# An iterated grouped convolution on eight cores: a channel total finished by GpSimd, its sum moved behind another convolution, copies kept in pairs

## The chip, the cores and the metric

The kernel runs on all 8 cores of one Trainium2 chip. Each core computes one image of the batch of eight, with nothing exchanged between cores. The metric is device time in microseconds of the slowest core. Before the change the median of three runs is 918.88 us (918.48 to 921.03).

## What is computed

The input x is (8, 96, 56, 56). A layer normalisation over channels and a relu give a non-negative image, which is divided by its channel sum. Then 25 iterations of a multiplicative update run, with 3x3 convolutions in 4 groups of 24 channels. Cut to what matters:

```python
def body(i, h):
    recon = conv_transpose2d(h, w, padding, groups)
    ratio = x / (recon + EPS)
    h = h * conv2d(ratio, w, padding, groups)
    h = h / (h.sum(axis=1, keepdims=True) + EPS)
    return h
h = lax.fori_loop(0, 25, body, h0)
x = x_in + h
```

After the loop, y = x_in + h goes through a layer normalisation, a two-layer network with a gelu (96 to 384 to 96) and a residual addition. The sum in the fourth line of the body runs over all 96 channels of a pixel: it is the channel total that the change is about.

## The kernel before, in words

**Layout.** The 128 partitions are four blocks of 32, one for each of four image rows (row modulo 4), and a block holds the 24 channels of a group, padded to 32. The free axes are group g (0 to 3), slot (14 rows of four) and column. The slots are cut in two strips, A (7 slots) and B (7, or 8 for the reconstruction), so a plane, which is a strip and a group, has 392 or 448 elements per partition. Each plane has its own PSUM bank. Two copies of h and of the ratio r exist, one shifted by two rows: h_even and h_odd, r_even and r_odd. TensorE runs pairs of matmuls on the two halves of its columns, one reading the even copy, one the odd. h is kept as a float16 high part and a float16 low part, so the transposed convolution of a plane is nine steps: six on the high part (`transposed_high`) and three on the low part (`transposed_low`). The convolution of the ratio (`conv`) is in float32, three steps; each float32 matmul shows as two records.

**One iteration, engine by engine.** Every engine's order is written out by hand, and semaphores join the engines. TensorE: strip B's channel sum of the iteration before, the transposed convolutions of A and then of B, `conv` of B0, of A0 to A3, strip A's channel sum, `conv` of B1, B2, B3. ScalarE: ln and exp of each reconstructed plane give the seed of a reciprocal (`recon_log`, `recon_exp`), the shifted copies of B's ratio (`copy_ratio`), the seeds of the two channel totals (`sum_seed`, L589 and L592), and high parts of h (`high_part`, L670, and for planes A0 and A3 the shifted copies too, L676 and L680). VectorE: a Newton step and the ratio (L883, L889), the product of h with the convolution (`product`, L897), the channel inverse in two dependent steps (`channel_inverse`, L904 and L907), the normalisation (`normalise`, L910), and the shifted copies of the other high parts (`shift_down`, L916, and `shift_up`, L920). GpSimd: the products of seed and x (L355), two partial sums over the groups for each strip (`partial_sum`, L363 and L366), and the low parts (`low_part`, L371, a subtraction). SyncE issues DMAs: the shifted copies of A's ratio (L294, L295) and of the low parts (L300, L301).

**The channel sum.** GpSimd adds planes 0 and 1 and then plane 2 of a strip into usum. `channel_sum` on TensorE (L463 to L471) waits for that, multiplies usum with a matrix of minus ones (L466: two matmuls, four records), waits for the product of plane 3 and adds that plane in the same way (L470: four more records). So a strip's sum is eight records. ScalarE takes the seed of its reciprocal from PSUM; VectorE refines it in two steps and multiplies the four planes by it.

**The end of VectorE's iteration,** which the change reorders: product A3, the first inverse step of A, product B1, the second step, normalise A0, product B2, normalise A1 and A2, product B3, then shift_down A1, normalise A3, shift_up A1, shift_down A2, the inverse of B, shift_up A2, normalise B0 and the rest of B. TensorE's `transposed_high` of a plane waits for its shift_up. In the last iteration the inverse of A is not split by a product; the normalised planes and y follow at once, and TensorE takes y's mean (L405) between convolutions B2 and B3.

Of the kernel before, what the change touches and what calls it, by code (L numbers as in the profile page):

```python
# [50 lines left out]
def build_nnmf_block(nc, x_shifted, x_phases, w_taps, ln_params, w1, b1, w2, b2, out):  # L51
# [17 lines left out]
    with ExitStack() as ctx:  # L69
# [3 lines left out]
        def sem(name):  # L73
            return ctx.enter_context(nc.semaphore(name))
# [85 lines left out]
        def h_slots(s):  # L160
            return slice(H_CUT[s], H_CUT[s + 1])
# [70 lines left out]
        lo_shifted = plane_sems("lo_shifted")  # L232
        part_done = [sem("part_done_a"), sem("part_done_b")]
        chan_done = [sem("chan_done_a"), sem("chan_done_b")]
        log_done = sem("log_done")
        norm_seed_ready = sem("norm_seed_ready")
        norm_step = sem("norm_step")
# [99 lines left out]
        @block.gpsimd  # L337
        def _(pool):
            pool.memset(wt_t[:, :, :, :, :, :].bitcast(f32), 0.0)
            pool.memset(wt_c[:, :, :, :, :], 0.0).then_inc(wt_cleared, 1)  # L340
            for n, eps in enumerate(GUARDS):
                last = pool.memset(guard[:, n:n + 1], eps)
            last.then_inc(guard_set, 1)

            even, odd = (t[:, :, :, :, :].bitcast(f32) for t in (h_even, h_odd))
            inner = slice(1, 1 + W // 2)
            for g in range(GROUPS):
                pool.memset(even[:, g, 0, 0:SLOTS, inner], h_fill_pair)
                last = pool.memset(odd[:, g, 0, 1:SLOTS, inner], h_fill_pair)
            last.then_inc(h_filled, 1)  # L350
            def xseed_step(it, s, g):
                if it == 0:
                    pool.wait_ge(x_ready[s], g + 1)
                pool.wait_ge(seed_ready[s], nth(it, g))
                pool.tensor_tensor(seed_plane(xseed, g, s), xn_plane(s, g), seed_plane(seed, g, s), ALU.mult)\  # L355
                    .then_inc(xseed_ready[s], 1)

            def partial_sum(it, s, g):
                strip = usum[:, h_slots(s), :]
                pool.wait_ge(u_ready[s], nth(it, g))  # L360
                if g == 1:
                    pool.wait_ge(u_ready[s], nth(it, 0))
                    pool.tensor_tensor(strip, h_plane(s, 0), h_plane(s, 1), ALU.add).then_inc(part_done[s], 1)  # L363
                else:
                    pool.wait_ge(part_done[s], it * 2 + 1)
                    pool.tensor_tensor(strip, strip, h_plane(s, 2), ALU.add).then_inc(part_done[s], 1)  # L366

            def low_part(it, s, g):
                high, low = (h_even[:, g, part, h_slots(s), 2:2 + W] for part in range(2))
                pool.wait_ge(hi_ready[s], nth(it, g))  # L370
                pool.tensor_tensor(low, h_plane(s, g), high, ALU.subtract).then_inc(lo_ready[s], 1)  # L371

            for it in range(N_ITER):
                xseed_step(it, A, 0)
                xseed_step(it, B, 0)
                xseed_step(it, A, 1)
                if it == 0:
                    xseed_step(it, B, 1)
                    xseed_step(it, A, 2)
                else:  # L380
                    xseed_step(it, A, 2)
                    xseed_step(it, B, 1)
                xseed_step(it, A, 3)
                xseed_step(it, B, 2)
                xseed_step(it, B, 3)
                partial_sum(it, A, 1)
                partial_sum(it, A, 2)
                partial_sum(it, B, 1)
                partial_sum(it, B, 2)
                if it < LAST:  # L390
                    for s in range(STRIPS):
                        for g in range(GROUPS):
                            low_part(it, s, g)

        @block.tensor
        def _(pe):
# [53 lines left out]
            def conv(it, s, g):  # L450
                pe.wait_ge(r_by_act, nth(it, g))
                if s == A:
                    pe.wait_ge(r_by_dma[g], (it + 1) * SHIFT_DMA)
                a, e = H_CUT[s], H_CUT[s + 1]
                dst = conv_bank(s, g)
                for kx in range(3):
                    for tile, src in ((0, r_even), (64, r_odd)):
                        last = pe.matmul(dst[tile:tile + 64], wt_c[:, g, kx, :, :].rearrange("p a b -> p (a b)"),  # L458
                                         src[:, g, a:e, kx:kx + W],
                                         start=kx == 0, stop=kx == 2, skip_group_check=True)  # L460
                last.then_inc(conv_done[s], 1)

            def channel_sum(it, s):  # L463
                pe.wait_ge(part_done[s], (it + 1) * 2)
                for tile in (0, 64):
                    pe.matmul(channel_bank(s)[tile:tile + 64], negones[:, tile:tile + 64], usum[:, h_slots(s), :],  # L466
                              start=True, stop=False, skip_group_check=True)
                pe.wait_ge(u_ready[s], nth(it, GROUPS - 1))
                for tile in (0, 64):
                    last = pe.matmul(channel_bank(s)[tile:tile + 64], negones[:, tile:tile + 64],  # L470
                                     h_plane(s, GROUPS - 1), start=False, stop=True, skip_group_check=True)  # L471
                last.then_inc(chan_done[s], 1)
# [42 lines left out]
            for it in range(N_ITER):  # L515
                if it > 0:
                    channel_sum(it - 1, B)
                    transposed_high(it, A, 0)
                    transposed_high(it, A, 1)
                    transposed_low(it, A, 0)  # L520
                    transposed_high(it, A, 2)
                    transposed_low(it, A, 1)
                    transposed_high(it, A, 3)
                    transposed_low(it, A, 2)
                    transposed_low(it, A, 3)
                    for g in range(GROUPS):
                        transposed_high(it, B, g)
                        transposed_low(it, B, g)
                conv(it, B, 0)
                for g in range(GROUPS):  # L530
                    conv(it, A, g)
                channel_sum(it, A)
                conv(it, B, 1)
                conv(it, B, 2)
                if it == LAST:
                    y_mean(A)
                conv(it, B, 3)
# [212 lines left out]
        def _(dve):  # L750
# [141 lines left out]
            def product(it, s, g):  # L892
                dve.wait_ge(conv_done[s], nth(it, g))
                if it == 0:
                    dve.tensor_scalar(h_plane(s, g), conv_bank(s, g), h_fill, None, ALU.mult).then_inc(u_ready[s], 1)
                else:
                    dve.tensor_tensor(h_plane(s, g), h_plane(s, g), conv_bank(s, g), ALU.mult)\  # L897
                        .then_inc(u_ready[s], 1)

            def channel_inverse(it, s, between=None):  # L900

                total, seed_of_it = channel_bank(s), norm_strip(norm, s, h_size(s))
                dve.wait_ge(norm_seed_ready, norm_seed_rank(it, s) + 1)
                step(dve.scalar_tensor_tensor(total, total, -EPS * H_SCALE, seed_of_it, ALU.add, ALU.mult))  # L904
                if between:
                    between()
                step(dve.scalar_tensor_tensor(total, total, 2.0, seed_of_it, ALU.add, ALU.mult))  # L907

            def normalise(it, s, g):
# [22 lines left out]
            for it in range(N_ITER):  # L932
# [34 lines left out]
                if it == LAST:  # L967
                    channel_inverse(it, A)
                else:
                    channel_inverse(it, A, between=lambda: product(it, B, 1))  # L970
                    normalise(it, A, 0)
                    product(it, B, 2)
                    normalise(it, A, 1)
                    normalise(it, A, 2)
                    product(it, B, 3)
                    shift_down(it, A, 1)
                    normalise(it, A, 3)
                    shift_up(it, A, 1)
                    shift_down(it, A, 2)
                    channel_inverse(it, B)  # L980
                    shift_up(it, A, 2)
                    normalise(it, B, 0)
                    normalise(it, B, 1)
                    normalise(it, B, 2)
                    shift_high(it, B, 0)
                    normalise(it, B, 3)
                    shift_high(it, B, 1)
                    shift_high(it, B, 2)
# [69 lines left out]
```

## Time and profile before

| | |
|---|---|
| median of 3 runs | 918.88 us (918.48 to 921.03) |
| the profiled execution's own time | 918.56 us |
| its span, slowest core | 916.8 us (all cores 911.7 to 916.8) |
| TensorE matmul busy | 879.0 us, 96% of the span |
| VectorE busy | 670.4 us, 73% |
| ScalarE busy | 563.0 us, 61% |
| GpSimd busy | 486.6 us, 53% |
| granted TensorE clock, mean | 0.988 |

The profile is one execution of one core. Times are in microseconds from the start of the span. PE is TensorE's matmul, PEld its weight load, DVE is VectorE, ACT is ScalarE, POOL is GpSimd and SP is SyncE; a q behind the name is the engine's instruction queue. The form ps<-usum,negones names what is written and what is read, L466 the line. A row that ends in x4 has joined four like instructions. Brackets give the time for which the engine was idle just ahead of the row, and who ended it. The ends of matmuls are modelled.

### The profile page before, as it was taken

To read this page: it belongs to the slowest core of one execution; us is meant where nothing else is said; L and a number is where in the kernel's file an instruction comes from. 1 tells how busy PE (TensorE), PEld (TensorE's weight loads), DVE (VectorE), ACT (ScalarE), POOL (GpSimd) and SP (SyncE) were. 2 spreads that over 40 slices of the span, in tenths; PEclk is the share of its full clock that TensorE was granted. 3 is DMA by queue.
4 is the path that set the end of the run, shared out by engine and by line. 5 is a ranking of instruction groups with operands and counts; after the bars stand their busy time and mean duration, and the time that the engine had idled before them with its cause. 6 is when DMAs were issued, how large, how long until landed. Compare 5 with 4: busy or idle time off the path is not lost.

```text
span 916.8 us, 17280 instructions; the slowest of 8 cores (911.7 to 916.8 us)
## 1 busy us (share of the span) xinstructions
PE 879.0 (96%) x6636; PEld 420.2 (46%) x6636; DVE 670.4 (73%) x1303; ACT 563.0 (61%) x1064; POOL 486.6 (53%) x512
## 2 busy tenths in 40 slices
PE   7779999999999999999999999999999999999688
PEld 4434445444544544544454454445445445444234
DVE  6868768767877876877787787778778768777731
ACT  3738567556756856765675675567568557656252
POOL 2237556556655755655675565566557556556000
PEclk9989999999999999999999999999999999999898
DMA  4032113112212211211221121122122112112142
GB/s 114 11 95 72 33 42 73 43 35 67 56 38 54 71 35 41 72 48 41 59 60 40 47 72 39 43 64 56 37 54 72 35 39 73 48 38 61 70 151 77
DMA packets 58627, 52.14 MB, mean 57 GB/s; under 512 B 16208, under 2 KB 58288, under 8 KB 58416
## 3 DMA queue, kind: packets, MB, share of 16 engines
q1 hardware_dynamic: 52320, 48.32, 20.7%
q10 hardware_dynamic: 6224, 2.71, 1.2%
q8 instruction: 52, 0.85, 0.4%
q14 instruction: 31, 0.25, 0.1%
HBM read 6.63 MB, written 4.42 MB: 12 GB/s over the span
## 4 chain that ended last, share of the span: by engine, by line
PE 80%; ACT 5%; DMA 5%; DVE 5%; POOL 2%; issue 2%; SPq 1%; POOLq 0%; DVEq 0%
PE ps L458 41%; PE ps L419 26%; PE ps L470 4%; PE ps L466 3%; PE ps L405 3%; DMA h_odd<-h_even 3%; ACT norm L589 2%; ACT norm L592 1%; DVE ps L907 1%; DVE ps L904 1%; PE ps L572 1%; DMA xn<-in_x_shifted_dram 1%; POOL h_even L371 1%; PE ps L557 1%; DMA n_scratch<-xn 1%
## 5 line engine op out<-in xcount | busy, mean ns | idle before, releaser
L458 PE MATMUL ps<-r_even,wt_c 128*64 128x392 f32 x1200 | 406.4, 494 | 5.6 <-ACT r_odd L660 3.7
L458 PE MATMUL ps<-r_odd,wt_c 128*64 128x392 f32 x1200 | 406.4, 494 | 0.0
L419 PE MATMUL ps<-h_odd,wt_t 128*64 128x392 f16 (+1 forms) x1728 | 326.0, 345 | 6.0 <-DMA h_odd<-h_even 3.6
L419 PE MATMUL ps<-h_even,wt_t 128*64 128x392 f16 (+1 forms) x1728 | 326.0, 345 | 0.0
L355 POOL TENSOR_TENSOR xseed<-xn,seed 128x392 f32<-128x392 f32 (+1 forms) x200 | 214.7, 1090 | 102.9 <-ACT seed L650 92.2
L458 PEld LDWEIGHTS ps<-r_even,wt_c 128*64 128x64 f32 x1200 | 162.1, 136 | 217.3 <-issue 192.1
L419 PEld LDWEIGHTS ps<-h_odd,wt_t 128*64 128x64 f16 x1728 | 183.9, 109 | 143.4 <-DVE h_odd L920 16.4
L371 POOL TENSOR_TENSOR h_even<-h,h_even 128x392 f16<-128x392 f32 x192 | 167.5, 888 | 70.4 <-ACT h_even L670 69.8
L419 PEld LDWEIGHTS ps<-h_even,wt_t 128*64 128x64 f16 x1728 | 183.9, 109 | 0.2
L458 PEld LDWEIGHTS ps<-r_odd,wt_c 128*64 128x64 f32 x1200 | 161.9, 136 | 12.6 <-issue 12.5
L897 DVE TENSOR_TENSOR h<-h,ps 128x392 f32<-128x392 f32 x192 | 105.3, 559 | 84.9 <-PE ps L458 84.8
L889 DVE SCALAR_TENSOR_TENSOR r_even<-ps,xseed 128x392 f32<-128x392 f32 x200 | 117.0, 595 | 35.1 <-POOL xseed L355 31.7
L363 POOL TENSOR_TENSOR usum<-h 128x392 f32<-128x392 f32 x50 | 50.8, 1016 | 155.3 <-DVE h L897 147.6
L670 ACT ACTIVATE h_even<-h 128x392 f16<-128x392 f32 x192 | 96.0, 525 | 47.1 <-DVE h L910 46.3
L589 ACT ACTIVATE norm<-ps,guard 128x392 f32<-128x392 f32 (+1 forms) x56 | 33.0, 590 | 140.2 <-PE ps L470 129.6
L644 ACT ACTIVATE seed<-ps,guard 128x392 f32<-128x392 f32 (+1 forms) x200 | 117.8, 600 | 1.6
L883 DVE SCALAR_TENSOR_TENSOR ps<-ps,seed 128x392 f32<-128x392 f32 x200 | 114.6, 595 | 0.8
L650 ACT ACTIVATE seed<-seed 128x392 f32<-128x392 f32 (+1 forms) x200 | 107.9, 551 | 4.8
L910 DVE SCALAR_TENSOR_TENSOR h<-h,ps 128x392 f32<-128x392 f32 x200 | 105.3, 558 | 2.7
L659 ACT ACTIVATE r_odd<-r_even 64x392 f32<-64x392 f32 x100 | 53.1, 531 | 40.7 <-DVE r_even L889 39.4
L366 POOL TENSOR_TENSOR usum<-usum,h 128x392 f32<-128x392 f32 x50 | 50.8, 1017 | 40.0 <-DVE h L897 36.6
L904 DVE SCALAR_TENSOR_TENSOR ps<-ps,norm 128x392 f32<-128x392 f32 x50 | 28.7, 574 | 55.6 <-ACT norm L592 54.1
(77 smaller groups left out, 644.5 us busy)
## 6 DMA issues: line engine op xcount, KB each, us to landing
h_odd<-h_even SPq DMA_DIRECT2D x384, 52.5 KB, 2.0
r_odd<-r_even SPq DMA_DIRECT2D x100, 101.5 KB, 2.1
r_odd<-r_even SPq DMA_DIRECT2D x100, 87.0 KB, 2.2
x_res<-in_x_phases_dram SPq DMA_DIRECT2D x1, 1568.0 KB, 6.8
y_scratch<-h SPq DMA_DIRECT2D x2, 784.0 KB, 7.6
n_scratch<-xn SPq DMA_DIRECT2D x2, 784.0 KB, 5.1
m_n<-n_scratch SPq DMA_DIRECT2D x8, 147.0 KB
m_y<-y_scratch SPq DMA_DIRECT2D x8, 147.0 KB
```

What stands on the lines that cost most here:

```text
L355: pool.tensor_tensor(seed_plane(xseed, g, s), xn_plane(s, g), seed_plane(seed, g, s), ALU.mult)\
L371: pool.tensor_tensor(low, h_plane(s, g), high, ALU.subtract).then_inc(lo_ready[s], 1)
L419: last = pe.matmul(dst[tile:tile + 64], wt_t[:, w_part, g, kx, :, :] .rearrange("p a b -> p (a b)"), src[:, g, h_part, a:e, col:col + W], ...
L458: last = pe.matmul(dst[tile:tile + 64], wt_c[:, g, kx, :, :].rearrange("p a b -> p (a b)"), src[:, g, a:e, kx:kx + W], start=kx == 0, stop ...
L644: act.activation(seed_plane(seed, g, s), recon_bank(s, g), ACT.Ln, bias=guard[:, eps:eps + 1], scale=-1.0).then_inc(recon_logged[s], 1)
L650: act.activation(dst, dst, ACT.Exp, scale=-1.0).then_inc(seed_ready[s], 1)
L659: act.activation(r_odd[0:64, g, h_slots(B), 1:1 + W], r_even[64:128, g, h_slots(B), 1:1 + W], ACT.Copy)
L670: act.activation(h_even[:, g, 0, h_slots(s), 2:2 + W], h_plane(s, g), ACT.Copy)\
L883: dve.scalar_tensor_tensor(prod, prod, -eps, seed_plane(seed, g, s), ALU.add, ALU.mult)\
L889: dve.scalar_tensor_tensor(r_even[:, g, r_slots(s), 1:1 + W], recon_bank(s, g), 2.0, seed_plane(xseed, g, s), ALU.add, ALU.mult).then_inc( ...
L897: dve.tensor_tensor(h_plane(s, g), h_plane(s, g), conv_bank(s, g), ALU.mult)\
L910: dve.scalar_tensor_tensor(h_plane(s, g), h_plane(s, g), H_SCALE, channel_bank(s), ALU.mult, ALU.mult).then_inc(h_ready[s], 1)
```

## The change

On GpSimd a new step, total, adds plane 3 of strip A into usum as well, behind strip A's two partial sums. On TensorE the eight records of strip A's channel sum, which stood ahead of `conv` of B1, become one sum of usum (four records) behind `conv` of B1. On VectorE product B1 moves from between the two steps of A's inverse to ahead of both, and shift_down and shift_up of planes A1 and A2 stay together as shift_high: A1's pair ahead of normalise A3, A2's pair ahead of the inverse of B. Strip B's sum is unchanged.

```diff
+            def total(it):
+                strip = usum[:, h_slots(A), :]
+                pool.wait_ge(part_done[A], (it + 1) * 2)
+                pool.wait_ge(u_ready[A], nth(it, GROUPS - 1))
+                pool.tensor_tensor(strip, strip, h_plane(A, GROUPS - 1), ALU.add).then_inc(total_done, 1)
...
                 partial_sum(it, A, 2)
+                total(it)
                 partial_sum(it, B, 1)
...
+            def channel_total(it):
+
+                pe.wait_ge(total_done, it + 1)
+                for tile in (0, 64):
+                    last = pe.matmul(channel_bank(A)[tile:tile + 64], negones[:, tile:tile + 64], usum[:, h_slots(A), :],
+                                     start=True, stop=True, skip_group_check=True)
+                last.then_inc(chan_done[A], 1)
...
                     conv(it, A, g)
-                channel_sum(it, A)
                 conv(it, B, 1)
+                channel_total(it)
                 conv(it, B, 2)
...
                 else:
-                    channel_inverse(it, A, between=lambda: product(it, B, 1))
+                    product(it, B, 1)
+                    channel_inverse(it, A)
                     normalise(it, A, 0)
                     product(it, B, 2)
                     normalise(it, A, 1)
                     normalise(it, A, 2)
                     product(it, B, 3)
-                    shift_down(it, A, 1)
+                    shift_high(it, A, 1)
                     normalise(it, A, 3)
-                    shift_up(it, A, 1)
-                    shift_down(it, A, 2)
+                    shift_high(it, A, 2)
                     channel_inverse(it, B)
-                    shift_up(it, A, 2)
                     normalise(it, B, 0)
```

## Rows read from the trace of the kernel before

**Rows 1.** The chain that ended last, 450 to 520 us: start, duration, what.
```profile
464.15 0.60 ACT norm L589
...
465.34 0.58 DVE ps L904
...
466.56 0.28 DVE h_odd L920
...
496.57 0.60 ACT norm L589
```

**Rows 2.** Timeline, TensorE, same iteration: start, duration, instructions.
```profile
454.92 0.83 PE L466 MATMUL ps<-usum,negones 128*64 128x392 f32 x4
455.76 0.88 PE L470 MATMUL ps<-h,negones 128*64 128x392 f32 x4
456.47 0.49 PE L458 MATMUL ps<-r_even,wt_c 128*64 128x392 f32 x1
...
462.39 0.84 PE L466 MATMUL ps<-usum,negones 128*64 128x392 f32 x4
463.23 0.88 PE L470 MATMUL ps<-h,negones 128*64 128x392 f32 x4
463.94 0.34 PE L419 MATMUL ps<-h_odd,wt_t 128*64 128x392 f16 x1
...
466.08 0.34 PE L419 MATMUL ps<-h_odd,wt_t 128*64 128x392 f16 x1
```

**Rows 3.** Timeline, VectorE, same iteration.
```profile
455.14 0.56 DVE L897 TENSOR_TENSOR h<-h,ps 128x392 f32<-128x392 f32 x1 [1.42 <-PE ps L458]
...
459.81 0.56 DVE L910 SCALAR_TENSOR_TENSOR h<-h,ps 128x392 f32<-128x392 f32 x1
460.64 0.56 DVE L897 TENSOR_TENSOR h<-h,ps 128x392 f32<-128x392 f32 x1 [0.26 <-PE ps L458]
...
463.20 0.90 DVE L916 COPY h_odd<-h_even 64x392 f16<-64x392 f16 x1
...
466.86 1.51 DVE L910 SCALAR_TENSOR_TENSOR h<-h,ps 128x392 f32<-128x392 f32 x3
...
471.19 0.27 DVE L916 COPY h_odd<-h_even 64x392 f16<-64x392 f16 x1
```

**Rows 4.** Timeline, ScalarE, same iteration.
```profile
460.41 0.53 ACT L676 ACTIVATE h_odd<-h 64x392 f16<-64x392 f32 x1 [2.57 <-DVE h L910]
...
462.06 0.95 ACT L670 ACTIVATE h_even<-h 128x392 f16<-128x392 f32 x2
```

**Rows 5.** Timeline, GpSimd, same iteration.
```profile
459.37 1.02 POOL L363 TENSOR_TENSOR usum<-h 128x392 f32<-128x392 f32 x1 [4.55 <-DVE h L897]
461.28 1.02 POOL L366 TENSOR_TENSOR usum<-usum,h 128x392 f32<-128x392 f32 x1 [0.89 <-DVE h L897]
462.25 2.56 POOL L371 TENSOR_TENSOR h_even<-h,h_even 128x392 f16<-128x392 f32 x3
...
471.21 0.96 POOL L371 TENSOR_TENSOR h_even<-h,h_even 128x392 f16<-128x392 f32 x1 [0.53 <-ACT h_even L670]
```

**Rows 6.** SyncE's timeline; the DMA issues with KB and landing; waits, 60 to 270 us.
```profile
463.67 0.58 SPq L301 DMA_DIRECT2D h_odd<-h_even  x1
...
h_odd<-h_even SPq DMA_DIRECT2D x384, 52.5 KB, 2.0
...
PEld ps L419 <- DMA h_odd<-h_even: 6.8, 11, 1.4
```

**Rows 7.** Timeline, TensorE and its weight loads: first convolution; the last iteration's mean.
```profile
477.35 0.13 PEld L458 LDWEIGHTS ps<-r_even,wt_c 128*64 128x64 f32 x1 [0.17 <-ACT r_odd L660]
...
851.68 1.54 PE L405 MATMUL ps<-h,negones 128*64 128x392 f32 x8 [1.01 <-DVE h L929]
```

**Rows 8.** Busy time by stretch: length, engines with counts, PEclk, DMA share, GB/s.
```profile
850.00:853.00 3.00, 1.99 (x14) 0.63 (x10) 3.00 (x8) 0.00 (x0) 0.00 (x0) 1.00 0.00 0
...
864.20:871.00 6.80, 3.19 (x10) 1.24 (x12) 4.92 (x10) 1.11 (x2) 0.00 (x0) 0.50 0.33 119
```

More of the change, by code:

```diff
@@ L234, in build_nnmf_block @@
         chan_done = [sem("chan_done_a"), sem("chan_done_b")]
+        total_done = sem("total_done")
         log_done = sem("log_done")
@@ L898, in product, with channel_inverse @@
                         .then_inc(u_ready[s], 1)
-            def channel_inverse(it, s, between=None):
+            def channel_inverse(it, s):
                 total, seed_of_it = channel_bank(s), norm_strip(norm, s, h_size(s))
@@ L904, in channel_inverse @@
                 step(dve.scalar_tensor_tensor(total, total, -EPS * H_SCALE, seed_of_it, ALU.add, ALU.mult))
-                if between:
-                    between()
                 step(dve.scalar_tensor_tensor(total, total, 2.0, seed_of_it, ALU.add, ALU.mult))
```

## The prediction

> **What bounds the kernel now.** I read the chain of waits first, then the timelines of TensorE and the elementwise engines over one iteration in the middle, then the waits by stretch. The chain [rows 1] runs along TensorE with one excursion per iteration: strip B's channel sum, seed on ScalarE, two inverse steps on VectorE, a half-plane copy (L920), back to TensorE. From one such sum to the next is 32.42 us (464.15 to 496.57), and there are 24 such turns. The reader should see that the excursion ends in a copy only because shift_up of A2 is queued behind strip B's inverse.
>
> The second thing to see is that the elementwise engines are as tight as TensorE. The first convolution waits for a ScalarE copy at 477.35 [rows 7], and strip B's sum starts at 462.39 [rows 2] just as GpSimd's last partial sum ends (461.28 + 1.02 = 462.30) [rows 5]. So a gain must be followed through both TensorE and the chain product, partial sum, seed, inverse, normalise.
>
> **TensorE's part.** Each strip sum is eight records and takes 1.55 us (454.92 to 456.47) [rows 2]: the first four 0.83 until the second four start, where a dense four would take a third of a plane's 1.97 (456.47 to 462.39 is three planes), 0.66. The rest is a wait for product A3, which starts at 455.14 [rows 3]. The change leaves four records without that wait, 0.66: TensorE gets 1.55 - 0.66 = 0.89 us per iteration. If that were all, 24 turns would give 21 us. I don't count it, because of what follows.
>
> **Strip A's chain.** With convolution A3 ending at 454.92: product A3 ends at 455.70 [rows 3]; GpSimd follows a product by 0.08 (461.28 behind the product that ended at 461.20) [rows 3, 5]. The new addition is the same in-place operation as the one of 1.02 us, so it ends at 456.80. It stands in GpSimd's idle 4.55 us before strip B's first partial sum [rows 5], so nothing behind it on that queue, strip B's partial sums first, is late. Convolution B1, now started at 454.92, ends at 456.89, so channel_total, with convolutions B2 and B3 queued behind its wait, waits for nothing more and runs to 456.90 + 0.83 = 457.73. Before, the sum ended at 455.76 + 0.88 = 456.64: strip A's total is 1.09 late. From a sum's last record to the inverse is 1.23 (464.11 to 465.34) [rows 1, 2] and the inverse takes 1.22 (465.34 to 466.56) [rows 1]. Product B1 has moved ahead of the inverse; it is ready at about 457.2 and done before 458.96, so it costs nothing. Normalise A0 starts at 458.96 + 1.2 = 460.16, against 459.81 before [rows 3]. The 0.35 is small because the old inverse was split by a wait for B1.
>
> **Strip B's sum.** Product B2 stays behind normalise A0: a pitch of 0.48 later, 460.64, exactly where it was [rows 3], when it waited for its convolution. Hence the partial sum again ends at 462.30 and strip B's sum again starts at 462.39. TensorE, through with B3 at 461.52, idles 0.87 us. So nearly all of the 0.89 turns into a wait. What is left: product B3 now ends at 462.6, before the second four records need it (463.05), so the sum ends at 463.88 instead of 464.11, 0.23 sooner, with the seed ready at 465.08.
>
> **The copies.** They share something with GpSimd: a copy that met a running low-part subtraction took 0.90 (463.20 to 464.10), finishing 0.14 after a subtraction's boundary (462.25 + two of three in 2.56 = 463.96) [rows 3, 5]; one that started 0.02 before a subtraction took 0.27 and that subtraction 0.96 instead of 0.85 (471.19, 471.21) [rows 3, 5]. In the new order, with normalise A0 at 460.16: ScalarE's four operations from 0.60 behind it (459.81 to 460.41) put high part A1 at 462.41 to 462.94 (2.25 behind, as 462.06) [rows 3, 4]. So shift_down A1 starts at 462.97. GpSimd's subtractions stay at 462.25, so the second starts at about 463.09. The copy is 0.12 ahead of it and passes, to 463.25. shift_up A1 meets the second subtraction and waits to 464.1; normalise A3 takes 0.59 with its lag; the A2 pair meets the end of the third subtraction and is done at 465.3 to 465.4. That, not the seed, lets strip B's inverse start at 465.3 to 465.4, and normalise B0 at 466.5 to 466.6 instead of 466.86 [rows 3], since shift_up A2 no longer stands between. **Gain 0.24 to 0.35; I take 0.30.** The bounds of the unknown, where the pair falls against the subtractions: 0.53 if the seed decides (465.11), and minus 0.5 if the first copy misses its gap (rival below).
>
> From normalise B0 the chain to the first convolution is unchanged (ScalarE's high parts, seeds, GpSimd's products, ratio, copies), so it moves as a block. TensorE must not be later: starting the transposed convolutions at 463.71, without the wait for the copy that ends the excursion at 466.84 [rows 1], it can be at the first convolution 0.4 sooner than 477.45, so the block decides.
>
> **What takes some back.** First, the low halves' DMAs. Their issue hangs on GpSimd at 463.1, unmoved. In the middle of the kernel they are just in time: the second DMA of A0, 463.67, lands 2.0 us after issue, 465.67 [rows 6]; TensorE took them up at 466.08, 2.14 behind its first transposed record at 463.94 [rows 2], and would now at about 465.8. In the six early iterations they are late already: 6.8 us of waits in the 60 to 270 us stretch [rows 6]. There TensorE starts from a landing that the change doesn't move, so I count no gain in these 6 of 24 turns. Second, the last iteration: all of y follows strip A's inverse, with no split inverse to absorb the 1.09, so plus 1.1 us.
>
> **Sum.** 18 x 0.30 = 5.4 less 1.1 gives 4.3 us. The profiled execution took 918.56 (span 916.8 and 1.8 around it), so 914.3; the median shown, 918.88, is 0.3 above it, so **914.6 us**. Within the likeliest case, 0.24 to 0.35 per turn and 17 to 19 turns give 913 to 916. A measurement of this kernel can tell about 0.3%, 2.8 us, from no change.
>
> **A term of the last iteration.** TensorE waits 1.01 us for y there (before 851.68) [rows 7]; now convolution B2 ends 0.89 sooner and y comes 1.09 later, so the wait is 3.0. In the stretch with the old wait the granted clock stayed at 1.00 (2.4 GHz); over 864.2 to 871, where TensorE was busy 3.19 us of 6.80, it was 0.50 (1.2 GHz) [rows 8]. I take no fall; were one to come, up to half of such a 6.8 us stretch, 3.4 us, is added. The Trainium skill, TensorE: Matmul & The Clock Gate, HAM oscillation, warns that idle gaps between bursts of matmuls put the array back to the low clock. By that rule the new gaps speak against this change; the rows of this case show none for gaps of 1 us, and by it alone the sum would be 918.
>
> **The rivals.**
> - **The copy misses its gap (slower).** Place: shift_down A1 against the second subtraction. It decides if high part A1 is over 0.12 us later than worked out. Then shift_down ends at 464.1, shift_up only at the third boundary, 464.95, normalise A3 and the A2 pair follow, and strip B's inverse starts at 466.15: normalise B0 at 467.37, 0.5 late. 24 x 0.5 + 1.1 = 13 us: 932. For it: in the kernel before, the first copy does meet a subtraction. Against: the rows leave 0.12 and ScalarE's order is unchanged. Chance 0.17.
> - **The wait swallows all.** Strip B's sum starts where it did; if the A2 pair costs as much ahead of strip B's inverse as behind it, normalise B0 stays and only the end's 1.1 remains: 920. Also if channel_total waits on GpSimd 0.2 to 0.3 longer than worked out. Chance 0.20.
> - **TensorE's limit is reached.** If copies and subtractions don't meet, the seed decides and the period falls by 0.4 to 0.5, in 18 to 24 turns: 6 to 11 us, 909 to 914, say 910. For it: the pair leaves GpSimd fewer meetings. Against: the subtractions run until 464.8. Chance 0.10.
> - **The clock falls in the last iteration**, otherwise as forecast: 918. Chance 0.05.
>
> **The numbers.** The forecast has 0.48. Faster by over 0.3% (below 916.1): most of the forecast, 0.43, and the third rival, 0.10: 0.53. Slower (above 921.6): the first rival and a little of the second: 0.20. Within: 0.27. The range, 909 to 925, holds the forecast, the second, third and fourth rival and the cases between, in which the copy misses only in some iterations; outside is most of the first rival and little below. Signs are mixed, so the likeliest one's own range is 913 to 916.
>
> **What would show it.** In the changed profile: channel_total's four records dense behind B1; GpSimd's added operation in the old gap; TensorE idle 0.9 us before strip B's sum, on GpSimd's partial sum; shift_down A1 short and shift_up A1 about 0.9; steady turns of 32.1 us, the six early ones as before. If shift_down A1 takes 0.9, or the idle before strip B's sum is gone, a step here is wrong.

## The result, and the profile after

| | before | after |
|---|---|---|
| median | 918.85 us (918.48 to 921.03, 4 runs) | 930.01 us (928.77 to 931.1, 4 runs) |
| profiled execution, its span | 918.56, 916.8 us | 930.32, 928.5 us |
| matmul busy | 879.0 us, 96% | 858.5 us, 92% |
| GpSimd busy | 486.6 us, 53% | 512.1 us, 55% |

The ratio is 1.0119, with a 95% interval of 1.01 to 1.0138: the change makes the kernel slower by 11 us, where 914.6 was forecast and 909 to 925 given as the range. In the experiments below, a few executions in which one die ran at a lower clock are left out (three of six with x6_placed_last_new, at most one with any other kernel).

The page of the kernel after shows where the time is. First a DMA queue from the table of queues (packets, MB, share), then the shares of the chain by engine, then from the table of costly groups the matmuls and the weight loads of the transposed convolutions (L427, which was L419), whose last columns are busy time and mean, idle time ahead and what ended it:

```profile
q8 instruction: 51, 0.84, 0.4%
...
PE 60%; DMA 8%; POOL 8%; DVE 7%; SPq 7%; ACT 6%; issue 2%; POOLq 0%; DVEq 0%
...
L427 PE MATMUL ps<-h_odd,wt_t 128*64 128x392 f16 (+1 forms) x1728 | 325.8, 345 | 20.0 <-DMA h_odd<-h_even 19.5
...
L427 PEld LDWEIGHTS ps<-h_odd,wt_t 128*64 128x64 f16 x1728 | 183.6, 109 | 155.7 <-DMA h_odd<-h_even 39.9
```

The page before, with the counts of matmuls and weight loads in its first row:

```profile
PE 879.0 (96%) x6636; PEld 420.2 (46%) x6636; DVE 670.4 (73%) x1303; ACT 563.0 (61%) x1064; POOL 486.6 (53%) x512
...
q8 instruction: 52, 0.85, 0.4%
...
PE 80%; ACT 5%; DMA 5%; DVE 5%; POOL 2%; issue 2%; SPq 1%; POOLq 0%; DVEq 0%
...
L419 PE MATMUL ps<-h_odd,wt_t 128*64 128x392 f16 (+1 forms) x1728 | 326.0, 345 | 6.0 <-DMA h_odd<-h_even 3.6
```

TensorE's matmuls wait 19.5 us for the low halves' DMAs where they waited 3.6 us. On the chain, DMAs have gone from 5% to 8% and SyncE's queue from 1% to 7%.

Now one turn in the middle, on core 4. Its convolution A3 ends at about 424.72, so 30.20 is to be taken off the times of rows 1 to 5 to compare. Timeline of all engines: start, duration, instruction, and in brackets the idle time ahead with its releaser.

```profile
425.64 1.01 POOL L373 TENSOR_TENSOR usum<-usum,h 128x392 f32<-128x392 f32 x1 [1.02 <-DVE h L913]
...
426.71 0.88 PE L475 MATMUL ps<-usum,negones 128*64 128x392 f32 x4
...
430.04 0.56 DVE L924 SCALAR_TENSOR_TENSOR h<-h,ps 128x392 f32<-128x392 f32 x1
...
432.12 2.56 POOL L378 TENSOR_TENSOR h_even<-h,h_even 128x392 f16<-128x392 f32 x3
...
432.22 0.88 PE L482 MATMUL ps<-usum,negones 128*64 128x392 f32 x4 [0.68 <-POOL usum L367]
...
432.85 0.28 DVE L930 COPY h_odd<-h_even 64x392 f16<-64x392 f16 x1 [0.35 <-ACT h_even L686]
...
433.14 0.83 DVE L934 COPY h_odd<-h_even 64x392 f16<-64x392 f16 x1
...
433.81 0.59 ACT L605 ACTIVATE norm<-ps,guard 128x392 f32<-128x392 f32 x1 [0.57 <-PE ps L486]
...
434.88 0.27 DVE L934 COPY h_odd<-h_even 64x392 f16<-64x392 f16 x1
...
435.19 0.57 DVE L920 SCALAR_TENSOR_TENSOR ps<-ps,norm 128x392 f32<-128x392 f32 x1
...
436.40 1.51 DVE L924 SCALAR_TENSOR_TENSOR h<-h,ps 128x392 f32<-128x392 f32 x3
...
436.74 1.38 SPq L301 DMA_DIRECT2D h_odd<-h_even  x1
...
440.22 0.11 PEld L427 LDWEIGHTS ps<-h_odd,wt_t 128*64 128x64 f16 x1 [0.89 <-DMA h_odd<-h_even]
```

Down to the eleventh of these rows the turn is the forecast one. GpSimd's total (L373) stands in its old gap, the sum (L475) runs as four records, TensorE idles ahead of strip B's sum on GpSimd (0.68, forecast 0.87), the first copy of A1 starts at 432.85, 0.12 us ahead of GpSimd's second subtraction (432.12 + 2.56 / 3 = 432.97), and passes (0.28), the second waits (0.83), the A2 pair is done at 435.15, and strip B's normalise starts at 436.40, against 466.86 - 30.20 = 436.66 before [rows 3]: 0.26 sooner, where 0.24 to 0.35 was forecast. The last two rows were not forecast. An issue on SyncE takes 1.38 us, where one took 0.58 [rows 6], and TensorE waits for what those issues bring.

What is there at that moment? The traffic of the DMA queues in the stretch 435.6 to 437.6 of the same core (packets, MB, share of 16 engines; below, count, KB and median time to landing):

```profile
q8 instruction: 1, 0.02, 3.4%
...
h_odd<-h_even SPq DMA_DIRECT2D x3, 52.5 KB, 2.8
```

One packet of queue q8: 16 KB of instructions, below called a fetch, in flight for about 1.1 us (3.4% of 16 engines in 2 us). With it, the low halves land a median 2.8 us after issue and not 2.0 [rows 6]. The kernel before shows both cases, in an early turn (105.2 to 107.2, core 5) and in a later one (301.5 to 303.5, where no row of q8 appears):

```profile
q8 instruction: 1, 0.02, 3.2%
...
h_odd<-h_even SPq DMA_DIRECT2D x3, 52.5 KB, 2.6
...
h_odd<-h_even SPq DMA_DIRECT2D x5, 52.5 KB, 2.0
```

**Where q8 falls.** A turn of the kernel before has 256 matmul records (144 of transposed convolutions, 96 of convolutions, 16 of sums) and as many weight loads, 512 instructions; the waits between them, which these counts leave out, come on top. The whole run has 2 x 6636 = 13,272, and q8 has 52 packets of 16 KB, which is one for 256 of them. So there are two fetches per turn, and in the kernel before they come a little earlier in each turn, as they must where a turn has a little over 512. In the trace, counted from the start of strip B's seed on ScalarE, the first fetch of a turn starts at 0.8 to -0.9 us in the first seven turns of each core, and at -3.8 to -7.5 in the others. The change takes away four records and four weight loads, so a turn has 504 and the fetches come a little later in each: at -0.1 at first, then at 1.4, 2.9 and 4.1. The low halves of strip A are issued from -0.8 to 3.6 us where nothing holds them up, and land some 2 us later, so in the kernel after the fetch is in flight among them in every turn. Here are all turns of all eight cores (23 on each, from one seed of strip B to the next; a fetch counts as early if it starts more than 1.5 us ahead of the seed; in no kernel here does one start between -3.6 and -1.0):

| kernel | turns with an early fetch: median, mean | turns with the fetch among the DMAs: median, mean |
|---|---|---|
| before | 128: 32.41, 32.48 us | 56: 32.99, 32.93 us |
| after | 0 | 184: 32.97, 32.95 us |

The Trainium skill, Advanced Engine Details and Errata, section ISA Cache, gives the instruction cache a line of 16 KB that holds 256 instructions. The packets of q8 agree: 16 KB each, 52 for 13,272. The Trainium skill, DMA: Bandwidth & Descriptors, section Issuing engines are not separate DMA queues, says that DMAs started by ScalarE, SyncE or GpSimd run on the same 16 engines and interleave. The late landings would fit a fetch that shares those engines; which engine carried a fetch is in no row here.

Theory 1 is then that the change's own gain is there and that the fetches, moved by the 8 instructions fewer per turn, eat more than it. Theory 2 is that the change itself makes the turns longer, with the copies and their waits, and that the fetches are a side effect.

### The profile page after: what moved, and what is told of

It is laid out like the page before. It is cut to its first block, busy times and chain, and to the rows that moved or that the text cites. A ratio compares the mean times of both kernels' runs of the same rounds, so it can differ in the third digit from the quotient of the medians.

```text
span 928.5 us, 17106 instructions; the slowest of 8 cores (921.1 to 928.5 us)
## 1 busy us (share of the span) xinstructions
PE 858.5 (92%) x6536; PEld 419.4 (45%) x6536; DVE 670.0 (72%) x1303; ACT 566.3 (61%) x1064; POOL 512.1 (55%) x537
## 4 chain that ended last, share of the span: by engine, by line
PE 60%; DMA 8%; POOL 8%; DVE 7%; SPq 7%; ACT 6%; issue 2%; POOLq 0%; DVEq 0%
PE ps L466 32%; PE ps L427 20%; DMA h_odd<-h_even 6%; POOL h_even L378 5%; SPq L301 4%; PE ps L413 3%; SPq L302 3%; POOL usum L367 3%; ACT norm L605 2%; ACT norm L608 2%; PE ps L475 2%; DVE h L924 2%; DVE ps L921 2%; DVE ps L920 2%; DVE h L913 1%
## 5 line engine op out<-in xcount | busy, mean ns | idle before, releaser
L427 PE MATMUL ps<-h_odd,wt_t 128*64 128x392 f16 (+1 forms) x1728 | 325.8, 345 | 20.0 <-DMA h_odd<-h_even 19.5
L427 PE MATMUL ps<-h_even,wt_t 128*64 128x392 f16 (+1 forms) x1728 | 325.8, 345 | 0.0
L427 PEld LDWEIGHTS ps<-h_odd,wt_t 128*64 128x64 f16 x1728 | 183.6, 109 | 155.7 <-DMA h_odd<-h_even 39.9
L427 PEld LDWEIGHTS ps<-h_even,wt_t 128*64 128x64 f16 x1728 | 183.6, 109 | 0.7
L660 ACT ACTIVATE seed<-ps,guard 128x392 f32<-128x392 f32 (+1 forms) x200 | 119.8, 601 | 9.0 <-PE ps L427 5.5
L924 DVE SCALAR_TENSOR_TENSOR h<-h,ps 128x392 f32<-128x392 f32 x200 | 105.2, 558 | 3.2
L934 DVE COPY h_odd<-h_even 64x392 f16<-64x392 f16 x144 | 80.4, 558 | 1.9
```

The source lines that it names most:

```text
L427: last = pe.matmul(dst[tile:tile + 64], wt_t[:, w_part, g, kx, :, :] .rearrange("p a b -> p (a b)"), src[:, g, h_part, a:e, col:col + W], ...
L660: act.activation(seed_plane(seed, g, s), recon_bank(s, g), ACT.Ln, bias=guard[:, eps:eps + 1], scale=-1.0).then_inc(recon_logged[s], 1)
L924: dve.scalar_tensor_tensor(h_plane(s, g), h_plane(s, g), H_SCALE, channel_bank(s), ALU.mult, ALU.mult).then_inc(h_ready[s], 1)
L934: dve.tensor_copy(h_odd[0:64, g, 0, a + 1:e + 1, 2:2 + W], h_even[64:128, g, 0, a:e, 2:2 + W])\
```

## Experiments

The first four ran on one chip, beside a kernel before of 919.5 us, the other four on another, beside one of 919.3 us.

**x1_spare_pair: give the 8 instructions back.** The changed kernel with an unused sum behind convolution B3.

```diff
+            def spare_pair():
+                for tile in (0, 64):
+                    pe.matmul(conv_bank(A, 0)[tile:tile + 64], negones[:, tile:tile + 64], usum[:, h_slots(A), :],
+                              start=True, stop=True, skip_group_check=True)
...
                 conv(it, B, 3)
+                if it < LAST:
+                    spare_pair()
```

> The changed kernel with a sum that nothing uses (two matmul calls, eight instructions with their weight loads) behind convolution B3 of each turn, where TensorE idles 0.7 us: TensorE's instructions per turn are again as many as before the change. Theory 1, TensorE's instruction blocks (one packet of 16 KB each, some 0.9 to 1.6 us on one DMA engine) meet the low halves' DMAs because the shorter turn has them come at the same place of every turn: they drift out of that place after some six turns as before the change, the waits for the low A2 and A3 halves go, later turns are 32.1 to 32.2 us, the kernel 914 to 918. Theory 2, the low halves are late only because TensorE wants them about 0.3 us sooner than before: nothing changes, turns stay at 33.0, 928 to 932.

Measured: 916.2 us (913.78 to 919.39), ratio 0.9968 (0.9954 to 0.9983). More work on TensorE, and 14 us less than the changed kernel. The fetch comes early in 128 turns, which take 32.15 us in the median, and among the DMAs in 56, which take 32.81. Theory 1 gives this, theory 2 does not.

**x2_after_shifted: move the fetch by work ahead of the loop.** The changed kernel with 20 unused small matmul calls (80 instructions) before the first iteration, and nothing else.

```diff
+            def spare(calls):
+                for _ in range(calls):
+                    pe.matmul(ps[0:32, 0:32], negones[:, 0:32], negones[:, 0:32], start=True, stop=True)
...
             x_mean(B)
+            spare(6)
             variance(LN_X, A, r_size(A))
+            spare(7)
             variance(LN_X, B, r_size(B))
+            spare(7)
```

> The changed kernel with 20 small matmul calls that nothing uses (80 instructions with their weight loads) in TensorE's idle stretches ahead of the loop; the loop is untouched. Theory 1: the instruction blocks come 80 instructions sooner in every turn, some 6 us, ahead of the low halves' DMAs, and the waits go: turns of about 32.2, 914 to 918. Theory 2: the loop's own order sets the waits, 928 to 932.

Measured: 921.9 us (920.5 to 923.52), ratio 1.0029 (1.0016 to 1.0041). The total missed the expectation, since the fetch went on coming later by a little in each turn, and after 12 turns it was back among the DMAs. So one run shows both: 96 turns with an early fetch at 32.14 us and 88 others at 32.85. On core 4, TensorE's matmuls waited for low halves (total, times, longest) in ten early turns, 104 to 424 us, and in ten late ones, 490 to 810 us:

```profile
PE ps L427 <- DMA h_odd<-h_even: 0.6, 1, 0.6
...
PE ps L427 <- DMA h_odd<-h_even: 7.1, 12, 0.9
```

**x3_before_shifted: the fetch in the way of the kernel before.** 37 such calls (148 instructions) ahead of the loop of the kernel before.

```diff
             x_mean(B)
+            spare(12)
             variance(LN_X, A, r_size(A))
+            spare(12)
             variance(LN_X, B, r_size(B))
+            spare(13)
```

> The kernel before with 37 such calls (148 instructions) ahead of the loop. Theory 1: the second block of each turn, which came 8 to 12 us behind the start of strip B's seed, now comes 1.5 to 6 us behind it, among the low halves' DMAs; waits for low A2, A3 or B0 appear in most turns, and the kernel before slows to 924 to 933. Theory 2: 918 to 920, as before.

Measured: 931.2 us (928.25 to 933.59), ratio 1.0127 (1.0092 to 1.0162). No part of the change is in this kernel, and it is as slow as the changed one. Its fetch starts 1.8 to 4.7 us behind the seed in 183 of 184 turns, and these take a median 33.07 us.

**x4_before_pairs: the copies alone.** The kernel before with the pairs of copies and nothing else of the change: the price of the first rival, a first copy that meets a subtraction.

```diff
-                    shift_down(it, A, 1)
+                    shift_high(it, A, 1)
                     normalise(it, A, 3)
-                    shift_up(it, A, 1)
-                    shift_down(it, A, 2)
+                    shift_high(it, A, 2)
                     channel_inverse(it, B)
-                    shift_up(it, A, 2)
```

> The kernel before with only the copies in pairs (A1's pair ahead of normalise A3, A2's pair ahead of strip B's inverse); sums and the split inverse of A are as before. If copies wait for the subtraction that runs: shift_down A1 starts just behind a subtraction and takes 0.9, shift_up A1 0.8, the A2 pair 0.6, strip B's inverse starts at 2.0 instead of 1.2 us behind the sum; turns of about 32.9, 929 to 932. If the pairs cost nothing and only free normalise B0 from the copy in front of it: turns of 32.1, 911 to 915.

Measured: 927.2 us (926.75 to 929.02), ratio 1.0089 (1.0068 to 1.0111). Turns with an early fetch take 32.90 us, 0.49 more than before; the total is a little under the 929 to 932 of the first case. Timeline of VectorE and GpSimd:

```profile
465.06 2.55 POOL L371 TENSOR_TENSOR h_even<-h,h_even 128x392 f16<-128x392 f32 x3
...
466.01 0.89 DVE L916 COPY h_odd<-h_even 64x392 f16<-64x392 f16 x1
...
466.91 0.83 DVE L920 COPY h_odd<-h_even 64x392 f16<-64x392 f16 x1
...
467.77 0.56 DVE L910 SCALAR_TENSOR_TENSOR h<-h,ps 128x392 f32<-128x392 f32 x1
```

Both copies of A1 wait, each to the end of a subtraction (465.06 + two thirds of 2.55 = 466.76, and the third at 467.61, and 0.13 behind them). In the changed kernel the first took 0.28. So the rival's price was right, 0.49 against 0.5 forecast, and its condition did not come true: its 932 us are near the measured 930 by chance.

**x5_fetch_placed and x8_fetch_not_placed: the same turn, the fetch in two places.** Both are the changed kernel with two small unused 16-bit matmuls per turn, and with the old order of strip A's sum in the last iteration. A turn then has 508 instructions and its waits, so that the fetch should keep its place. They differ only in 12 calls (48 instructions) ahead of the loop, which x5 has (`spare(4)` three times, placed as in x2).

```diff
-                total(it)
+                if it < LAST:
+                    total(it)
...
+            def spare_turn():
+                for _ in range(2):
+                    pe.matmul(conv_bank(A, 0)[0:32, 0, 0:32], wt_t[:, 0, 0, 0, 0, 0:32], wt_t[:, 0, 0, 0, 0, 0:32], start=True, stop=True)
...
+                if it == LAST:
+                    channel_sum(it, A)
                 conv(it, B, 1)
-                channel_total(it)
+                if it < LAST:
+                    channel_total(it)
                 conv(it, B, 2)
...
                 conv(it, B, 3)
+                if it < LAST:
+                    spare_turn()
```

> The changed kernel with three things around it: 12 unused small matmul calls (48 instructions) ahead of the loop, two unused 32-column matmul calls in 16 bits behind the last convolution of each turn (4 instructions, so that a turn has 513 of TensorE and two fetches of 256 stay at nearly the same place), and in the last iteration the order of the kernel before (strip A's sum whole on TensorE, ahead of strip B's second convolution). Theory 1 (the 16 KB fetches of TensorE's instructions, landing among the low halves' transfers, ate the gain): the first fetch of a turn stays at -4 to -6 us from strip B's seed, the second at 9 to 10, in nearly all turns, turns take 32.13 to 32.16, and the run about 71 + 23 x 32.15 + 94.5 + 1.8 = 907 us (904 to 911), ratio 0.983 to 0.991. Theory 2 (the change itself makes the turns longer, the fetches are a side effect): turns of 32.5 and more though the fetches lie there, and 918 or more.

> The same as x5_fetch_placed without the 12 calls (48 instructions) ahead of the loop: work, order and instructions of every turn are equal, only the place of the fetch differs. Theory 1: the first fetch lies at 0 to -0.8 us from strip B's seed for most of the run, those turns take 32.5 to 33.3, and the run is 10 to 20 us longer than x5_fetch_placed (916 to 926). Theory 2: the same time within 1 us.

Measured: x5 908.7 us (908.25 to 909.39), ratio 0.9885 (0.9866 to 0.9904); x8 927.1 us (925.5 to 929.15), ratio 1.0085 (1.0069 to 1.0101). The 48 instructions ahead of the loop decide over 18 us; x8 is 1 us longer than expected. In x5 the fetch comes at -5.3 to -6.2 us in every turn, and the median of 184 turns is 32.14; in x8 it comes near -0.1, and the median is 32.93. DMA traffic over 2 us from 1.05 us ahead of the seed, core 4, first x8, then x5 (where only the low halves' own queue has a row):

```profile
q8 instruction: 1, 0.02, 4.4%
...
h_odd<-h_even SPq DMA_DIRECT2D x2, 52.5 KB, 3.3
```

```profile
q1 hardware_dynamic: 80, 0.05, 10.6%
...
h_odd<-h_even SPq DMA_DIRECT2D x3, 52.5 KB, 2.0
```

SyncE's timeline in the same two turns, x8 and x5:

```profile
464.17 0.46 SPq L301 DMA_DIRECT2D h_odd<-h_even  x1
464.68 1.94 SPq L302 DMA_DIRECT2D h_odd<-h_even  x1
466.66 0.60 SPq L301 DMA_DIRECT2D h_odd<-h_even  x1
```

```profile
422.68 0.46 SPq L301 DMA_DIRECT2D h_odd<-h_even  x1
423.19 0.60 SPq L302 DMA_DIRECT2D h_odd<-h_even  x1
423.83 0.60 SPq L301 DMA_DIRECT2D h_odd<-h_even  x1
```

Issued at the same place in the turn, the two DMAs in flight land 3.3 us after issue instead of 2.0. The second issue takes 1.94 us instead of 0.60, and every later low half is late by the 1.3 us. The delay goes with the fetch. In the 80 turns of x8 with one of under 1.0 us the first DMA landed a median 2.48 us after issue, and the turn took 32.75 us; in the 41 with one of over 1.2 us these are 2.96 and 33.22. In x5, where no fetch is there, they are 1.85 and 32.14. The rows of L428 (L427 of the changed kernel) on the pages of x5 and x8 add it up:

```profile
L428 PE MATMUL ps<-h_odd,wt_t 128*64 128x392 f16 (+1 forms) x1728 | 323.2, 345 | 0.5 <-DMA h_odd<-h_even 0.5
```

```profile
L428 PE MATMUL ps<-h_odd,wt_t 128*64 128x392 f16 (+1 forms) x1728 | 326.7, 345 | 19.4 <-DMA h_odd<-h_even 17.8
```

Theory 2 falls: with equal turns the time follows the fetch. And x5, the changed kernel with its fetches placed and the old last iteration, beats both kernels.

**x6_placed_last_new: the last iteration.** x5 with the change's order in the last iteration too (the `if it == LAST` and `if it < LAST` lines around the sums left out).

> The same as x5_fetch_placed, but with the change's order in the last iteration too. The prediction's tail (GpSimd's two additions in a row ahead of the first mean, TensorE idle 3 us instead of 1): 1.1 us longer than x5_fetch_placed, up to 3 us more where the granted clock falls to half behind the idle time; so 908 to 911. If the last iteration's order costs nothing: within 0.5 us of x5_fetch_placed.

Measured: 912.2 us (911.98 to 912.99), ratio 0.9926 (0.9903 to 0.995), 3.5 us above x5 (912.2 - 908.7) and 1 us above the expected 908 to 911. The rows of y's mean on core 5, x6, and the granted clock behind it (in the second row, length, then PE, PEld, DVE, ACT and POOL busy, then the clock):

```profile
842.30 4.51 PE L413 MATMUL ps<-h,negones 128*64 128x392 f32 x16 [2.98 <-DVE h L956]
...
842.40:846.80 4.40, 4.40 (x18) 1.79 (x20) 2.22 (x5) 0.00 (x0) 2.03 (x2) 0.61 0.44 162
```

and the same of x5:

```profile
840.45 2.85 PE L414 MATMUL ps<-h,negones 128*64 128x392 f32 x16 [1.01 <-DVE h L960]
...
840.40:843.30 2.90, 2.85 (x18) 1.34 (x20) 2.37 (x5) 0.00 (x0) 0.92 (x1) 1.00 0.09 30
```

The wait is the 3.0 us that was forecast. Behind it the clock fell to 1.2 GHz for a part of the mean (0.61 of 2.4 GHz is the average over both levels), which took 4.24 to 5.50 us on all eight cores of x6 and 2.85 on all eight of x5. In the changed kernel itself it fell on three cores (4.38 to 4.55 us) after the same 2.98 us of waiting, and not on the other five. The Trainium skill, TensorE: Matmul & The Clock Gate, HAM oscillation, has the rule that idle gaps between bursts of matmuls put the array back to the low clock. Eleven of the sixteen cores with this wait agree, in the last iteration; five don't. In the turns of x5 TensorE waits 0.53 us ahead of strip B's sum, and over 100 to 830 us of its core 4 the granted clock is 1.00.

**x7_placed_singles: what the pairs are worth.** x5 with the four copies in the order of the kernel before.

```diff
-                    shift_high(it, A, 1)
+                    shift_down(it, A, 1)
                     normalise(it, A, 3)
-                    shift_high(it, A, 2)
+                    shift_up(it, A, 1)
+                    shift_down(it, A, 2)
                     channel_inverse(it, B)
+                    shift_up(it, A, 2)
```

> The same as x5_fetch_placed, but with the four high copies on VectorE one by one, in the order of the kernel before (the inverse of strip A whole). What the pairing adds to the moved sum: the first copies of both orders pass ahead of GpSimd's second subtraction and the next ones wait for its end, so that turns are 32.2 to 32.45 and the run 2 to 6 us longer than x5_fetch_placed. If pairing is worth nothing by itself: turns of 32.15 and the same time.

Measured: 912.4 us (911.88 to 913.65), ratio 0.9926 (0.9911 to 0.9941), 3.7 us above x5. Turns take 32.27 us. VectorE's timeline:

```profile
426.15 0.57 DVE L938 SCALAR_TENSOR_TENSOR ps<-ps,norm 128x392 f32<-128x392 f32 x1
426.75 0.27 DVE L951 COPY h_odd<-h_even 64x392 f16<-64x392 f16 x1
427.06 1.51 DVE L941 SCALAR_TENSOR_TENSOR h<-h,ps 128x392 f32<-128x392 f32 x3
```

A single copy stands between the inverse and strip B's normalise again, as before. So of the 0.27 us by which an undisturbed turn is shorter (32.41 to 32.14), the sum and its order give 0.14 and the pairs 0.13. Alone, on the kernel before, the same pairs cost 0.49 (x4): there the first copy comes 0.1 us too late.

## Why the prediction was wrong

**TensorE's part, strip A's chain, strip B's sum: right.** Four dense records, a total late by 1.1, a normalise A0 at 430.04 (forecast: 460.16 - 30.20 = 429.96), an idle TensorE ahead of strip B's sum. Nearly all of the 0.89 became a wait, as the prediction said: 0.68 us for a forecast 0.87, and strip B's seed came 0.14 sooner (433.81, against 464.15 - 30.20 = 433.95) where 0.23 was forecast.

**The copies: right.** 0.26 per turn, taken as 0.30, and 0.27 in the undisturbed turns of x5 and x6. The copy kept the 0.12 us of room that was worked out, so the first rival's condition did not come true.

**What takes some back, first point: this step failed.** Of the low halves' DMAs it says: "Their issue hangs on GpSimd at 463.1, unmoved. In the middle of the kernel they are just in time". The issue is indeed unmoved (433.03, against 463.1 - 30.20 = 432.9). The step took the landing, 2.0 us behind issue, as fixed too, and it is not: it was read from turns in which no fetch fell there. The six early turns were seen to wait [rows 6] and were taken for turns in which the DMAs are late by themselves. They are the turns in which a fetch is in flight among those DMAs, and not a fixed number: in the kernel before they are 56 of 184, seven on each core, and in the kernel after all 184. The prediction counted 18 turns at -0.30. What came, from the means of the table: a turn of before takes (128 x 32.48 + 56 x 32.93) / 184 = 32.62 us, one of after 32.95, and 23 x 0.33 is 7.6 us longer. Of the signs that the prediction lists, the five within a turn came; the turns of 32.1 us did not.

The step that would have found it is a count. The change takes 8 instructions from TensorE's stream; q8's 52 packets and the 13,272 records of the page before show one packet for 256 instructions and so where the fetches stand; and the early turns show what a fetch among the low halves costs, 0.58 us per turn in the median (32.99 - 32.41). The prediction counted TensorE's instructions only as time on the engine.

**The last iteration: mis-sized.** The term was 1.1 us, with 3.4 more put on a rival with a chance of 0.05. The order of the last iteration costs 3.5 us (x6 less x5), clock included. The 1.1 came: counted from the seed of strip B that ends the 23 turns, and averaged over the cores, y's mean starts at 29.7 us in x5 and at 30.9 in x6. What the term left out is the clock, which makes that mean 1.7 us longer (4.54 for 2.85). In the changed kernel what the turns leave of the 11.2 us, 3.6 (11.2 - 7.6), lies mostly here: behind that seed it takes 97.7 us, the kernel before 94.0. Of these 3.7 us, y's mean starts 2.0 later, as a fetch meets the last turn's DMAs too, and takes 0.6 longer (the clock on three cores of eight); the other 1.1 lie behind it, and their cause stays open.

**With the fetches out of the way** the change takes 912.2 us (x6), where 914.6 was forecast: the six early turns gain as well once they are undisturbed. The kernel as changed has its fetches where they are, so this does not make the forecast right.

**The rivals.** None names the cause. That the wait swallows all did not happen, nor was TensorE's limit reached (32.14, not the 31.9 of a gain of 0.5).

## What to carry to other kernels

A change that adds or removes instructions on a long unrolled stream also moves where that stream's fetches fall. Before predicting, count the stream's instructions per turn, find the instruction queue's packets in the DMA view, and see what transfers they meet and how they drift from turn to turn. Where some turns of a steady loop are longer than others, look for what differs in them, other queues included, before taking the lateness for a property of the work. And where such a fetch costs, it can be put elsewhere: a constant count per turn near a multiple of 256, waits included, keeps it in place (508 and the waits here, where 504 let it come later and 512 earlier), and instructions ahead of the loop choose the place, which alone was worth 18 us here.

## What was not expected of the hardware

- A 16 KB instruction packet, in flight for 0.9 to 1.4 us in x8, delays the transfers that are in flight on the hardware's dynamic queue (its first two low halves land 2.2 to 3.4 us after issue, against medians of 1.85 and 2.01 in x5), and an issue on SyncE next to it takes longer (1.38 and 1.94 us for 0.60).
- The fetch was not seen to stop TensorE by itself: in x5 and x6, two fetches in each turn lie outside of the low halves of strip A, and the middle 80% of the turns of x6 take 32.13 to 32.17 us.
- After the same 2.98 us of waiting, the clock fell on three cores of eight in one kernel and on eight of eight in another whose instructions ahead of it differ little. What decides it stays open.
- The kernel before paid for its fetches too. x5's turns take 32.16 us in the mean, so 23 x (32.62 - 32.16) = 10.6 us, which is all that x5 gains (919.3 - 908.7); of it the change's own 0.27 is 6.2, and the rest is turns that a fetch no longer disturbs.
